# Experts in one PSUM bank, and the constants of a two-layer AdaLN kernel in other places of GpSimd's queue

## Chip, cores and metric

One Trainium2 chip, eight NeuronCores, one program on all of them. The metric is the device time in microseconds of the slowest core. Cores 0 to 3 work on batch element 0, cores 4 to 7 on element 1; no core talks to another.

## The reference

Two transformer layers over x of shape (2, 2048, 128), each modulated by a condition vector (shift, scale and gate for the attention and for the feed-forward part). Layer 0 has a causal linear attention with an inner feed-forward of width 512, and then a mixture in which 32 experts choose 8 tokens each. Layer 1 has a causal cosine attention of 8 heads and a mixture of 8 experts with the best two per token. The change lies in the expert choice of layer 0, which is, cut to what matters:

```python
logits = einsum('bsd,ed->bse', x, gate_w) + gate_b         # 32 experts
probs = softmax(logits, axis=-2)                           # over the tokens
vals_t, idx_t = top_k(probs.transpose(0, 2, 1), 8)         # 8 tokens per expert
merged = einsum('bked,bke->bed', tok, vals)                # one row per expert
h = gelu(einsum('bei,eih->beh', concat([merged, 1]), w1))  # w1 (32, 129, 512)
o = einsum('bej,ejo->beo', concat([h, 1]), w2)             # w2 (32, 513, 128)
out = zeros.at[idx].add(o * vals)                          # back to the tokens
```

So each expert sees one merged row: 32 products of a row of 128 with a matrix 128x512, a Gelu, and 32 of a row of 512 with a matrix 512x128.

## The kernel before

The program writes each engine's instruction list out by hand, in blocks for SP (all DMAs), GpSimd (`pool`), ScalarE (`act`), VectorE (`dve`) and TensorE (`pe`). Each engine works its list strictly in order; semaphores order the engines among each other. Tokens are handled in 16 tiles of 128 (`TILES`), in 4 groups (`GROUPS`) of 4 tiles. Every core does all of layer 0 for its batch element; in layer 1 it does a quarter of the queries and tokens.

SP's queue (L495 on) issues the condition, the modulation weights, x, then the small weights in the order of `SMALL` (L452), the biases of the experts B1T and B2T as the last two, then OB (L503), then W1 (32 x 128x512, in four parts), and the second modulation weights. The engines that need a small weight wait for all of them (`ALLW`), OB included. The four parts of W2 follow as the memory that they share with layer 0's temporaries (LATE) comes free. Behind the wait for `s_oe` (L515) stand the loads of layer 1.

GpSimd (L529 on) first clears HALF, IDENT, CAUSAL, the ones column of VX and two small zero pads behind MGTS and HES, and makes IDENT and CAUSAL by affine selects. VectorE and TensorE wait for these (`s_const` 5) before anything else. It then does the power -0.5 of each layer norm (`rsqrt`, L542), the gates, biases and joins. After the last `rsqrt("c")` (L592) stand the memset of VQ (L598, 128x4096; VQ holds the values of layer 1's attention, 32 columns per head with a one behind the 8 values), eight memsets of EIGHT, IDB (L602), the ones column of VQ (L604), EPS, and `gates(MOD1, 1)` (L606, L554 to L565: four operations on 128x256), which need the second modulation (ScalarE, L750). Then come the rsqrts of layer 1 (L608).

VectorE normalises the last group of tokens (L918, called from L1050), adds the gate bias to the logits (L1056), and chooses the tokens (L1058 to L1088): the eight highest logits per expert in four partition groups, small steps on 32 partitions (L1061 to L1080), then the mask and the weights SC (L1088). TensorE transposes the normalised tiles (L1371), makes the logits (L1542), turns SC (L1550) and merges the tokens (L1556 to L1561); VectorE writes the merged columns MGT, one column of 128 per expert (L1097).

The expert stage has 8 rounds (`ROUNDS`) of 4 experts (`COLG`). The four experts of a round run side by side in the four groups of 32 columns of TensorE: the weight operand is 32 columns of MGTS that start at the expert's column (L1580), so row 0 of the 32 output rows is the expert's and the others are rows of other experts, which nobody reads. The output, 4 x 32 rows by 512, goes to bank 2 or 3 in turn. ScalarE copies it to HROW (L762), TensorE turns the four 128x128 parts (L1572, `turn_rows`, one round late), VectorE adds the bias and takes the one column in 32 that counts (L1106). After the eighth, ScalarE does one Gelu (L764) into HE, and 128 products of 128 columns follow (L1594; an fp32 product is two instructions in the profile) into two banks, each expert its own 128 columns. ScalarE copies the two banks (L766), TensorE turns eight 128x128 blocks (L1600), VectorE adds the bias and repeats the 32 columns four times (OT, L1110), TensorE turns it back (L1603), VectorE multiplies by the gate (OE, L1114), and TensorE spreads the rows over the tokens (L1614). The columns of the second modulation are turned in front of that (L1607, L1366) and copied by VectorE (L1117, MODC). ScalarE loads its Sqrt table behind the expert stage and fills SPREAD (L773).

The product of W1:

```python
m = pe.matmul(BANK[2 + i % 2][32 * j:32 * (j + 1), :], MGTS[:, e:e + 32], W1[:, e, :],
              start=True, stop=True)                       # L1580
```

## Time and profile before

| | |
|---|---|
| median of 3 runs | 337.25 us (333.02, 337.25, 337.98) |
| profiled execution | 337.9 us |
| its span, core 7 (slowest) | 336.2 us |
| spans of all cores | 328.2 to 336.2 us |
| TensorE busy | 259.1 us, 77% of the span |
| VectorE busy | 204.3 us, 61% |
| ScalarE busy | 162.9 us, 48% |
| GpSimd busy | 133.9 us, 40% |

The time of an execution is a little longer than the span from its first to its last instruction. Engine names in the rows are PE (TensorE), PEld (its weight loads), DVE (VectorE), ACT (ScalarE), POOL (GpSimd), SP. PEclk is the clock that TensorE was granted, as a share of 2.4 GHz: 1.00 is full speed, 0.50 is 1.2 GHz.

### The profile page before, as it was taken

How to read it: one execution, taken by the hardware profiler on the slowest of the kernel's cores; microseconds unless marked ns; L12 is line 12 of the kernel's file. 1: busy time of each engine (PE TensorE's matmuls, PEld its weight loads, DVE VectorE, ACT ScalarE, POOL GpSimd, SP SyncE). 2: the span in 40 equal slices, each digit the busy share in tenths (PEclk: the TensorE clock that was granted, in tenths of full speed). 3: DMA queues.
4: the chain of work that ended last, by engine and by line, in shares of the span. 5: the costliest groups of instructions: out<-in, count | busy, mean ns of one | idle time of the engine just before them, and what ended most of it. 6: DMA issues, size and time to landing. Idle time of an engine off the chain costs nothing.

```text
span 336.2 us, 4981 instructions; the slowest of 8 cores (328.2 to 336.2 us)
## 1 busy us (share of the span) xinstructions
PE 259.1 (77%) x1699; PEld 167.0 (50%) x1699; DVE 204.3 (61%) x629; ACT 162.9 (48%) x295; POOL 133.9 (40%) x138
## 2 busy tenths in 40 slices
PE   1266779899972169983567769888779999999994
PEld 1144555546431043673556642323356777777782
DVE  1989674467435820007977575888476456675575
ACT  3265442235432223240475868988523645455651
POOL 1333924343406400002323004767531556896562
PEclk9999896999997558986555666888867888889999
DMA  6799900004349900007100000545300000000000
GB/s 163 194 319 331 312 10 0 2 0 143 107 149 275 298 29 2 2 2 149 55 0 3 0 0 19 145 142 169 96 0 0 0 2 1 1 0 2 0 3 31
DMA packets 9417, 26.52 MB, mean 79 GB/s; under 512 B 1904, under 2 KB 4656, under 8 KB 8368
## 3 DMA queue, kind: packets, MB, share of 16 engines
q1 hardware_dynamic: 9392, 26.20, 26.0%
q8 instruction: 14, 0.23, 0.3%
q14 instruction: 11, 0.09, 0.1%
HBM read 25.93 MB, written 0.26 MB: 78 GB/s over the span
## 4 chain that ended last, share of the span: by engine, by line
PE 56%; DVE 22%; ACT 10%; issue 4%; SPq 3%; POOL 2%; DMA 1%; DVEq 0%; ACTq 0%; POOLq 0%
PE pair L1767 15%; PE pair L1778 7%; PE pair L1471 5%; PE pair L1480 4%; DVE PROB L1228 4%; PE pair L1702 4%; DVE STATS L899 3%; PE pair L1580 3%; ACT PROB L840 3%; POOL RSTD L544 2%; PE pair L1594 2%; SPq L502 2%; PE pair L1452 2%; ACT KQS L782 2%; DVE MV L908 2%
## 5 line engine op out<-in xcount | busy, mean ns | idle before, releaser
L544 POOL TENSOR_TENSOR RSTD<-VAR,HALF 128x4 f32<-128x4 f32 x25 | 26.3, 1054 | 118.0 <-DVE VAR L913 117.8
L634 POOL TENSOR_TENSOR SCRATCH<-PROB,VQ 128x512 f32<-128x512 f32 x32 | 44.3, 1396 | 29.9 <-DVE HPART L1338 21.4
L1767 PE MATMUL pair<-FTPART,WPART 128*128 128x512 f32 x192 | 54.6, 427 | 0.4 <-DVE RL L1284 0.4
L1767 PEld LDWEIGHTS pair<-FTPART,WPART 128*128 128x128 f32 x192 | 40.1, 211 | 9.2 <-issue 1.3
L616 POOL TENSOR_TENSOR WPART<-WG,WPART 128x512 fp32r<-128x512 f32 x24 | 31.4, 1333 | 32.9 <-DVE WPART L1251 32.9
L1331 DVE TENSOR_TENSOR PROB<-pair,PROB 128x512 f32<-128x512 f32 x32 | 22.1, 692 | 27.9 <-PE pair L1767 27.9
L840 ACT ACTIVATE PROB<-pair 128x1024 f32<-128x1024 f32 x34 | 32.6, 1025 | 6.9 <-PE pair L1702 5.1
L864 ACT ACTIVATE PROB<-pair 128x512 f32<-128x512 f32 x32 | 19.2, 599 | 30.8 <-PE pair L1767 30.8
L1778 PE MATMUL pair<-HPART,WPART 128*128 128x512 f32 x96 | 29.0, 422 | 1.3 <-DVE HPART L1338 1.3
L1338 DVE TENSOR_TENSOR HPART<-SCRATCH,HPART 128x512 fp32r<-128x512 f32 x32 | 26.7, 848 | 0.0
L1228 DVE TENSOR_TENSOR PROB<-PROB,MASK 128x128 f32<-128x128 f32 (+1 forms) x34 | 21.6, 659 | 7.9 <-ACT PROB L840 7.8
L1702 PE MATMUL pair<-PROB,VQ 128*32 128x512 f32 (+15 forms) x256 | 22.7, 474 | 4.7 <-DVE PROB L1228 4.5
L1778 PEld LDWEIGHTS pair<-HPART,WPART 128*128 128x128 f32 x96 | 18.7, 203 | 7.5 <-DVE HPART L1338 2.8
L872 ACT ACTIVATE HPART<-SCRATCH 128x512 fp32r<-128x512 f32 x32 | 19.7, 626 | 1.9 <-POOL SCRATCH L634 1.1
L704 ACT ACTIVATE LATE<-pair,COLS 128x512 f32<-128x512 f32 x16 | 11.0, 688 | 16.8 <-PE pair L1471 16.8
L1471 PE MATMUL pair<-LATE,F1W 128*128 128x512 f32 x32 | 17.1, 670 | 0.7 <-ACT LATE L724 0.7
L1702 PEld LDWEIGHTS pair<-PROB,VQ 128*32 128x32 f32 x256 | 7.1, 119 | 17.2 <-DVE PROB L1228 8.5
L1637 PE MATMUL pair<-WQKV,FT 128*128 128x128 f32 x32 | 11.3, 454 | 5.3 <-ACT FT L787 3.3
L1480 PE MATMUL pair<-LATE,F2W 128*128 128x512 f32 x32 | 14.4, 592 | 0.0
L1687 PE MATMUL pair<-SCRATCH,KPAIR 64*128 64x512 bf16 (+15 forms) x128 | 13.4, 331 | 0.6 <-ACT PROB L840 0.6
L1623 PE MATMUL pair<-IDENT,ZA 128*128 128x128 f32 x16 | 4.4, 429 | 9.8 <-ACT ZA L647 9.8
L647 ACT ACTIVATE ZA<-H,SHIFT,RSTD 128x128 f32<-128x128 f32 x16 | 6.6, 480 | 11.1 <-issue 8.4
(253 smaller groups left out, 482.6 us busy)
## 6 DMA issues: line engine op xcount, KB each, us to landing
W<-in_w SPq DMA_DIRECT2D x4, 2048.0 KB, 20.5
LATE<-in_w SPq DMA_DIRECT2D x4, 2048.0 KB, 9.7
WG<-in_wg SPq DMA_DIRECT2D x8, 256.0 KB, 2.9
WG<-in_wu SPq DMA_DIRECT2D x8, 256.0 KB, 3.4
WG<-in_wd SPq DMA_DIRECT2D x8, 256.0 KB, 5.0
X<-in_x SPq DMA_DIRECT2D x4, 256.0 KB, 6.1
WMOD<-in_wmod SPq DMA_DIRECT2D x2, 384.0 KB, 17.3
F1W<-in_f1w SPq DMA_DIRECT2D x1, 256.0 KB, 3.8
```

What stands on the lines that cost most here:

```text
L544: rstd = pool.tensor_tensor(RSTD[:, g, :], VAR[:, g, :], HALF[:, :], ALU.pow)
L616: i = pool.tensor_tensor(WPART[1][:, m % RING, k, :], WG[:, m % 2, k, :], WPART[0][:, m % RING, k, :], ALU.subtract)
L634: pool.tensor_tensor(HW[:, n % WEIGHTED, :], HS[:, n % HIDDEN, :], CWB[:, n // FC, :], ALU.mult).then_inc(s_wt, 1)
L840: act.activation(PROB[:, u % 4], PAIRS[u % 3][:, :, :], ACT.Exp, scale=SIM_SCALE).then_inc(s_p, 1)
L1228: dve.tensor_tensor(first, first, mask, ALU.mult).then_inc(s_pm, 1)
L1331: dve.tensor_tensor(HS[:, n % HIDDEN, :], BANK[3 + n % 3], SILU[:, n % 2, :], ALU.mult).then_inc(s_hs, 1)
L1338: dve.tensor_tensor(HPART[1][:, k % HALVED, :], HW[:, k % WEIGHTED, :], HPART[0][:, k % HALVED, :], ALU.subtract).then_inc(s_hlo, 1)
L1471: pe.matmul(BANK[2 + c % 2], F1W[:, P * c:P * (c + 1)], XNT[:, GW * g:GW * (g + 1)], start=True, stop=True).then_inc(s_f1, 1)
L1480: i = pe.matmul(BANK[5], F2W[:, c, :], GH[:, g % 2, c, :], start=(c == 0), stop=(c == FC - 1))
L1702: i = pe.matmul(BANK[6 + q][32 * h:32 * (h + 1), GW - w:GW], VQ[:, kt, QH * q + h, :], PROB[:, u % 4, bank, at:at + w], start=(kt == 0), s ...
L1767: i = pe.matmul(BANK[3 * k + n % 3], WPART[w][:, m % RING, k, P * c:P * (c + 1)], FTPART[f][:, :], start=(step == 0), stop=(step == 2))
L1778: i = pe.matmul(BANK[7], WPART[w][:, m % RING, 2, P * c:P * (c + 1)], HPART[f][:, n % HALVED, :], start=(n == 0 and step == 0), stop=(n == ...
```

## The change

VQ is cleared at the start of GpSimd's list, and the expert stage keeps its columns in it: in every 32 numbers of VQ, the number at position 7 may hold a value and all the others are zero. MGT and HE are written with this step of 32. A window of 32 columns that starts `7 - i` after the start of block n then has the value of block n as its column i, and zeros beside it. With such a window as weights the expert of round i fills row i of its 32 output rows and adds zero to the others, so all eight rounds accumulate in one bank, and the same for W2. One copy, one turn and one addition serve all experts. B2 comes from the host in the layout of the rows, 128x128 with zeros in the rows without an expert, and a product with REORDER (a matrix of zeros and ones, built by four VectorE copies out of IDENT) brings the rows into the order of experts, four times below each other. In layer 1 the values of the attention overwrite positions 0 to 7.

In GpSimd's list, the two pads go, the memset of VQ moves ahead of the first `rsqrt`; `gates(MOD1, 1)` moves behind a wait for `s_mgt` (the merged columns), EIGHT, IDB and EPS follow, and the ones column waits for `s_eo` (the last W2 product). The modulation columns move in TensorE's list from behind the expert stage to between W1 and the turn of its rows, with their wait for the gates (`s_mod` 4); the wait for `s_gates` moves behind them. VectorE copies MODC before it adds the bias of W1.

```diff
-                 (B1T[:, :], "b1"), (B2T[:, :], "b2")]
+                 (B1T[:, :], "b1"), (B2R[:, :], "b2")]
...
+        STEPPED = VQ[:, :, :, ROUNDS - 1].rearrange("p t h -> p (t h)")
+        WINDOWS = VQ[:, :, :, :].rearrange("p t h r -> p (t h r)")
+        MGT = STEPPED[:, 0:E0]
+        HE = STEPPED.rearrange("p (i j c) -> p c j i", i=ROUNDS, j=COLG)
+        def window(n, i):
+            return WINDOWS[:, 32 * n + ROUNDS - 1 - i:32 * (n + 1) + ROUNDS - 1 - i]
...
-            pool.memset(MGTS[:, E0:], 0.0).then_inc(s_const, 1)
-            pool.memset(HES[:, E0 * FC:], 0.0).then_inc(s_const, 1)
             pool.affine_select(out=CAUSAL[:, :], ...
+            pool.memset(VQ[:, :, :, :], 0.0).then_inc(s_zero, 1)
...
-            pool.memset(VQ[:, :, :, :], 0.0).then_inc(s_zero, 1)
+            pool.wait_ge(s_mgt, 1)
+            gates(MOD1, 1)
             for e in range(E1):
                 pool.memset(EIGHT[:, e:e + 1], float(e)).then_inc(s_const, 1)
-            pool.wait_ge(s_const, 5)
+            pool.wait_ge(s_const, 3)
             pool.tensor_copy(IDB[:, :], IDENT[:, :]).then_inc(s_const, 1)
-            pool.wait_ge(s_zero, 4)
+            pool.memset(EPS[:, :], L2_EPS).then_inc(s_const, 1)
+            pool.wait_ge(s_eo, 1)
             pool.memset(VQ[:, :, :, DH:DH + 1], 1.0).then_inc(s_const, 1)
-            pool.memset(EPS[:, :], L2_EPS).then_inc(s_const, 1)
-            gates(MOD1, 1)
...
-            for i in range(ROUNDS):
-                act.wait_ge(s_eh, i + 1)
-                if i >= 2:
-                    act.wait_ge(s_ehtr, i - 1)
-                act.activation(HROW[:, i % 2, :], BANK[2 + i % 2], ACT.Copy).then_inc(s_hrow, 1)
-            act.wait_ge(s_hpre, ROUNDS)
-            act.activation(HE, HPRE[:, :], ACT.Gelu).then_inc(s_he, 1)
-            act.wait_ge(s_eo, 1)
-            act.activation(OROW, PAIRS[0]..., ACT.Copy).then_inc(s_hrow, 1)
+            act.wait_ge(s_eh, 1)
+            act.activation(HROW, BANK[2], ACT.Copy).then_inc(s_hrow, 1)
+            act.wait_ge(s_hpre, 1)
+            act.activation(HE, HPRE[:, :].rearrange("p (c j i) -> p c j i", c=FC, j=COLG), ACT.Gelu).then_inc(s_he, 1)
...
+            dve.wait_ge(s_zero, 4)
             dve.scalar_tensor_tensor(out=MGT, in0=BANK[4][:, 0:E0], ...
             masks()
...
+            reordered = IDENT[:, :].rearrange("p (j r) -> p r j", j=COLG)[:, 0:ROUNDS, :]
+            for g in range(GROUPS):
+                i = dve.tensor_copy(REORDER[:, g, :].rearrange("p (i j) -> p i j", j=COLG), reordered)
+            i.then_inc(s_reorder, 1)
+            dve.wait_ge(s_modt, 2)
+            dve.tensor_copy(MODC[:, :], ...).then_inc(s_modc, 1)
+            dve.wait_ge(s_ehtr, 1)
+            turned = BANK[6].rearrange("p (c j r) -> p c j r", c=FC, j=COLG)[:, :, :, 0:ROUNDS]
+            dve.tensor_tensor(HPRE..., turned, B1T..., ALU.add).then_inc(s_hpre, 1)
+            dve.wait_ge(s_eo, 1)
+            dve.tensor_tensor(OROW[:, :], BANK[0][:, 0:P], B2R[:, :], ALU.add).then_inc(s_orow, 1)
             dve.wait_ge(s_otr, 1)
             dve.wait_ge(s_mod, 4)
             dve.tensor_tensor(OE[:, :], BANK[2][:, 0:P], MOD[:, GB, :], ALU.mult).then_inc(s_oe, 1)
...
-            pe.wait_ge(s_gates, 2)
...
             for i in range(ROUNDS):
-                if i >= 2:
-                    pe.wait_ge(s_hrow, i - 1)
                 for j in range(COLG):
                     e = COLG * i + j
-                    m = pe.matmul(BANK[2 + i % 2]..., MGTS[:, e:e + 32], W1[:, e, :], start=True, stop=True)
-                m.then_inc(s_eh, 1)
-                if i:
-                    turn_rows(i - 1)
-            turn_rows(ROUNDS - 1)
+                    m = pe.matmul(BANK[2][32 * j:32 * (j + 1), :], window(e, i), W1[:, e, :],
+                                  start=(i == 0), stop=(i == ROUNDS - 1), skip_group_check=True)
+            m.then_inc(s_eh, 1)
+            pe.wait_ge(s_mod, 4)
+            modulation_columns(MOD1, BANK[5], (CB, SB, GB))
+            pe.wait_ge(s_gates, 2)
+            pe.wait_ge(s_hrow, 1)
+            for c in range(FC):
+                m = pe.transpose(BANK[6][:, P * c:P * (c + 1)], HROW[:, P * c:P * (c + 1)], IDENT[:, :])
+            m.then_inc(s_ehtr, 1)
...
-                            m = pe.matmul(PAIRS[0][32 * j:32 * (j + 1), i // 4, ...], HES[:, n:n + 32],
-                                          W2[:, COLG * i + j, c, :], start=(c == 0), stop=(c == FC - 1), ...)
+                            m = pe.matmul(BANK[0][32 * j:32 * (j + 1), 0:P], window(n, i), W2[:, COLG * i + j, c, :],
+                                          start=(i + c == 0), stop=(i == ROUNDS - 1 and c == FC - 1), ...)
             m.then_inc(s_eo, 1)
...
+            pe.wait_ge(s_reorder, 1)
+            pe.wait_ge(s_orow, 1)
+            pe.matmul(BANK[2][:, 0:P], REORDER..., OROW[:, :], start=True, stop=True).then_inc(s_otr, 1)
```

The waits for `s_const` of VectorE, ScalarE and TensorE count two fewer. HROW is now 128x512, B2R, OROW and REORDER are new tiles of 128x128, MGTS, HES, B2T and OT are gone. Of the lists of instructions, what the diff leaves out on VectorE is the eight additions of 128x16 and the addition OT, and on TensorE `turn_rows`, the eight transposes of OROW, the one of OT and the old place of the modulation columns.

## Rows read from the trace of the kernel before

**Rows 1.** Span and mean granted clock of three cores.

```profile
core 0: 330.9 us, clock 0.866
...
core 4: 330.1 us, clock 0.864
...
core 7: 336.2 us, clock 0.813
```

**Rows 2.** Timeline of core 7: start us, us, engine, line, operation, tiles.

```profile
72.83 1.11 DVE L918 TENSOR_SCALAR Z<-LATE,MV,RSTD 128x128 f32<-128x128 f32 x4
...
101.56 3.51 POOL L598 MEMSET VQ<- 128x4096 f32 x1
101.65 4.43 DVE L918 TENSOR_SCALAR VX<-X,MV,RSTD 128x128 f32<-128x128 f32 x4 [1.12 <-POOL RSTD L544]
...
105.58 0.41 POOL L604 MEMSET VQ<- 128x128 f32 x1
...
106.13 1.12 PE L1371 MATMUL pair<-IDENT,VX 128*128 128x128 f32 x4 [6.70 <-DVE VX L918]
```

**Rows 3.** Timeline of core 7 in the choice of tokens.

```profile
110.93 1.08 POOL L558 TENSOR_SCALAR Z<-MOD 128x256 f32<-128x256 f32 x1 [4.93 <-ACT Z L664]
...
111.63 1.23 DVE L1061 COPY CAND<-GTOP 32x8 f32<-32x8 f32 x4
...
113.99 0.72 POOL L565 TENSOR_TENSOR MOD<-Z 128x256 f32<-128x256 f32 x1
114.02 0.73 DVE L1074 TENSOR_SCALAR LEFT<-LEFT 32x32 f32<-32x32 f32 x1
...
115.00 0.75 DVE L1080 COPY KEPTG<-KEPT 32x9 f32<-32x9 f32 x4
```

**Rows 4.** Timeline of core 1, one step of the choice.

```profile
114.03 0.20 DVE L1074 TENSOR_SCALAR LEFT<-LEFT 32x32 f32<-32x32 f32 x1
```

**Rows 5.** Chain that ended last, core 7, expert stage: start us, us, what.

```profile
124.33 3.64 PE pair L1580 x16
...
137.78 0.61 ACT KTOK L762
...
138.43 0.67 PE pair L1572 x4
...
139.34 0.32 ACT HES L764
...
139.70 7.78 PE pair L1594 x256
...
147.51 1.03 ACT Z L766
...
149.90 0.30 DVE OT L1110
...
150.25 0.35 PE pair L1603
...
151.00 1.36 PE pair L1614 x11
```

**Rows 6.** Timeline of core 0, first two rounds of W1.

```profile
125.84 1.92 PE L1580 MATMUL pair<-W,MGTS 128*32 128x512 f32 x16 [0.63 <-DVE MGTS L1097]
```

**Rows 7.** Windows of core 7: us, busy by engine, PEclk, DMA share, GB/s.

```profile
104.50:106.10 1.60, 0.00 (x0) 0.00 (x0) 1.57 (x4) 0.00 (x0) 1.50 (x12) 0.51 1.03 236
124.30:128.00 3.70, 3.67 (x17) 0.69 (x18) 0.77 (x4) 0.60 (x1) 0.00 (x0) 0.50 0.00 0
...
256.00:300.00 44.00, 44.00 (x158) 33.34 (x157) 26.70 (x36) 23.48 (x42) 28.58 (x21) 0.81 0.00 1
```

**Rows 8.** Timeline of core 7, VectorE's first two operations.

```profile
1.99 0.37 DVE L877 TENSOR_REDUCE QUARTERS<-IDENT 128x32 f32<-128x128 f32 x1 [1.99 <-POOL CAUSAL L539]
...
6.51 0.30 DVE L879 COPY CROW<-CSIL 128x256 f32<-128x256 f32 x1 [4.16 <-ACT CSIL L642]
```

**Rows 9.** Chain that ended last, core 7, the start.

```profile
11.02 4.84 DMA OB<-in_o_b
```

More of the change, by code:

```diff
@@ L210, in build @@
             FOURS = sb0("FOURS", [P, P])
[L211 removed]
             B1T = sb0("B1T", [P, E0 * FC])
[L213 to L215 removed]
+            B2R = sb0("B2R", [P, P])
+            OROW = sb0("OROW", [P, P])
+            REORDER = sb0("REORDER", [P, GROUPS, E0])
         l1 = ExitStack()
@@ L1818, in layout @@
     w1, w2 = a["L0_ffn_w1"], a["L0_ffn_w2"]
+    b2 = np.zeros((COLG, P // COLG, P), np.float32)
+    b2[:, :ROUNDS] = w2[:, FF, :].reshape(ROUNDS, COLG, P).transpose(1, 0, 2)
     return {
```

60 lines of the change are left out of this document (14 added, 46 removed).

## The prediction

> **What bounds the kernel now.** I read the cores first. The slowest, core 7, has a span of 336.2 us; core 0 has 330.9 us, at a mean granted clock of 0.866 against 0.813 [rows 1]. The profiled execution took 337.9 us, 0.65 us above the median of 337.25, so a sum made on this execution carries over to the median unchanged. What follows is worked out on core 7.
>
> No engine bounds the span; a chain does, and the change touches it between 101 and 151 us. The timeline of the last normalisation before the experts shows the first step: L918 writes four 128x128 pieces and takes 4.43 us, from 101.65 us, while GpSimd's memset of VQ (L598, 128x4096) runs from 101.56 for 3.51 us. Four such pieces into Z take 1.11 us elsewhere [rows 2]. The reader should see that the two start together, and that TensorE's transposes (L1371) start only when L918 is through, after 6.70 us without work.
>
> In the choice of tokens the small steps of VectorE are the chain. L1061 (four copies of 32x8) takes 1.23 us and L1080 (four of 32x9) 0.75; L1074 takes 0.73 us, and ends at 114.75, just after GpSimd's last gate operation L565 ends at 114.71 [rows 3]. On core 1, where no gate operation runs at that moment, the same L1074 takes 0.20 us [rows 4].
>
> In the expert stage the chain of waits is TensorE alone from 124.33 to 139.70 us (W1, with eight turns of four transposes between the rounds), again to 147.48 (W2), and then a ladder of ScalarE copy, eight transposes, VectorE, transpose, VectorE, until the spreading product L1614 starts at 151.00 [rows 5].
>
> **The change, part by part.**
>
> 1. *The memset of VQ leaves L918.* GpSimd then has nothing to do between its rsqrt and the choice. L918 falls from 4.43 to 1.11 us: 3.32 us saved [rows 2]. The mechanism is that the memset and VectorE's tensor_scalar exclude each other; what is late next is L1371, which waits for nothing else. At its new place, behind the affine selects that end at 1.99 us, the memset would end near 5.5 us. VectorE's first copy (L879) starts at 6.51 us, since it waits for a DMA through ScalarE [rows 8]. Cover 1.0 us, cost 0; were it gone, the first modulation would slip by what is missing, though the chain of the start runs through the DMA of OB, not through it. GpSimd's first rsqrt is later still.
>
> 2. *The gates of the second layer leave the choice.* They are L558 to L565, 110.93 to 114.71 us [rows 3]. L1061 falls to the 0.75 us of L1080 (0.48 saved), L1074 from 0.73 to 0.20 (0.53), L1066 and the waits between some 0.15 (my estimate; it has the same form as L1074). Together 1.15 us, bounds 0.5 (only L1074) and 1.3. At the new place they start when the chosen tokens are merged and take the same 3.8 us. The product waits for them only in front of the modulation columns, which come after all W1 rounds, 9.4 us later: 5.6 us of cover, cost 0. Behind the waiting POOL instruction are queued the constants EIGHT, IDB, EPS, the ones column and the rsqrts of the second layer; the first rsqrt is wanted behind the spreading product, some 15 us later. If the gates were late, every microsecond would be one of the chain, as the columns stand in TensorE's queue ahead of the transposes.
>
> 3. *W1 in one bank.* Before: 124.33 to 139.70, 15.37 us. After, line by line: the first two rounds at half clock 3.64 us as now [rows 5]; six more at full clock. Core 0 ran its first two rounds at full clock with no turn between them in 1.92 us, 0.96 a round [rows 6], so 5.76. Then one ScalarE copy of the bank 0.61, four transposes 0.67, one VectorE addition of 128x128 (as L1110) 0.30, the Gelu 0.32, and five handovers of 0.02 to 0.05 us, 0.15. Sum 11.45: 3.92 us saved. The modulation columns (three transposes, about 0.6 us or less, less than the copy and its handovers) lie beside the ScalarE copy, and the copy of MODC and the four REORDER copies lie in VectorE's idle time. The zeros around each value cost nothing: 32 weight columns are loaded per product before and after. Accumulating in one bank instead of writing two in turn has no row of its own here; the nearest are the W2 products, which add four times into the same cells without a gap (256 instructions in 7.78 us, 0.030 each [rows 5]). Bounds: 0, and 0.3 us (one matmul's latency each round, 8 x 0.04). I take 0, by the W2 row. The strided stores of MGT and HE are of 32 and 128 elements per partition: 0 to 0.2 us, taken as 0.
>
> 4. *W2 and the tail.* W2 keeps its 256 instructions and 7.78 us. The tail was 147.48 to 151.00, 3.52 us. After: VectorE adds the bias out of the bank 0.30, one product with REORDER as L1603 0.35, the gate product 0.30, four handovers 0.16: 1.11. Saved 2.41 us. The ones of VQ (0.41 us in GpSimd, L604 [rows 2]) are now released by the same semaphore as the bias addition. The trace has no tensor_tensor of VectorE under a memset, so the bounds are 0 and 0.41 us; I take 0, because the bias addition reads its first operand from PSUM and the operations held in the rows so far are copies and tensor_scalars. The Trainium skill, SBUF — State Buffer, section Who interferes with whom, says that a VectorE instruction with at most one SBUF input, outside the two-port modes, does not contend with GpSimd; by that rule this add costs 0, and by the upper bound the time would be 326.6.
>
> 5. *The start.* The bias array grows from 16 to 64 KB, one DMA ahead of OB, whose landing (4.84 us from 11.02) is on the chain [rows 9]. At the 236 GB/s of a stretch with all DMA engines busy [rows 7] 48 KB are 0.2 us: -0.2, bounds 0 (the landing is latency) and -0.4.
>
> 6. *The clock.* On core 7 TensorE idles from 99.43 (6.70 before 106.13 [rows 2]), and the granted clock is 0.51, half, from 104.5 us on [rows 7]. L1371 takes 1.12 us there; the same four transposes take 0.67 at full clock [rows 5]. With 3.32 us less idle time it starts at 102.8, before the fall: +0.45 us. The gate-logit product behind it (four groups of 512 columns, in form a W1 round: 1.82 at half clock, 0.96 at full [rows 5, 6]) may still get the full clock too: another 0.9, taken as 0. The clock is still 0.50 until 128.0 us, 3.7 us into the W1 rounds, and full by the later transposes [rows 5, 7], so I assume two half-clock rounds again. Bounds: -0.9 (one half-clock round more) and +1.7 (none at all, as on core 0 [rows 6]).
>
> Sum: 3.32 + 1.15 + 3.92 + 2.41 - 0.2 + 0.45 = 11.05, 11.1 us. 337.9 - 11.1 = 326.8 for this execution, 337.25 - 11.1 = **326.2 us** for the median. Everything behind 151 us hangs on the spreading product, the loads of the second layer too (SP's queue waits for the gate product), and shifts with it; no instruction behind it is changed.
>
> **The rivals.**
>
> *A. The reduced clock of core 7 lasts longer or takes more cores.* Core 7 is at 0.81 from 256 to 300 us [rows 7], and is 5.3 us behind core 0 in the end [rows 1]. If the reduced stretch covers the now denser expert stage too, W1 costs 5.76 x 0.23 = 1.3 us more and the ladder some 0.3: 326.2 + 1.6 = 327.8. For it: the stage has fewer pauses. Against: core 0 runs the same work at full clock. The Trainium skill, TensorE: Matmul & The Clock Gate, section Seeing it yourself, states that a third core of a die with dense matmuls takes the whole die to 13/16; the 0.81 of the rows is that ratio, while core 4 of the same die has a mean of 0.864 and so did not share it [rows 1]; the trace agrees with the ratio and not with the reach. By that rule a denser stage speaks for this rival.
>
> *B. The reduced clock ends sooner or does not come.* Then cores like core 0 set the end: 330.9 - 11.1 + 1.7 = 321.5 us. For it: the lowest of the three runs before was 333.02, 4.2 below the median.
>
> *C. The long L918 has another cause* (the W2 transfer runs beside it). Then 3.32 and 0.45 are not gained: 330.0. Against: its end follows the memset's end, and elsewhere L918 is short.
>
> *D. Slower than before: the clock stays at half through the expert stage.* Place: from the first W1 round. If the activity that raised it came partly from the transposes that go, the rounds cost 8 x 1.82 = 14.6 instead of 9.4 (5.2 more), the four transposes 0.5, W2 at most twice its 7.78 (7.8 more), the first steps of L1614 0.8 (1.36 at 0.81 becomes 2.2). Sum 14.3, over the 11.1 gained: 340.4 us. Each microsecond spent at half clock costs half of it, so the sign turns only if the half clock lasts some 22 us longer than now, to about the end of W2. Against: between 124.3 and 128 us TensorE did W1 rounds and nothing else, and then the clock rose [rows 7].
>
> **How the numbers follow.** Forecast 0.70, A 0.10, B 0.12, C 0.03, D 0.03, 0.02 for what I don't see. Low end: B with the logit product at full clock, 321.5 - 0.9 = 320.6, rounded to 320.5. High end: C plus the unfavourable bounds of the start and the tail, 330.0 + 0.1 + 0.4 = 330.5. A measurement of this kernel can tell about 2 per cent, 6.7 us, from no change. Forecast, A and B and nearly all of C are faster by more than that (below 330.5): 0.93. D and the rest are within 2 per cent: 0.06. Slower by over 2 per cent: 0.01.
>
> **What would show it.** Right: L918's last four take 1.1 us together; the memset of VQ runs near 2 us; L1061 and L1074 near 0.75 and 0.20; the eight rounds of W1 follow each other without a transpose, in about 9.4 us on a core that starts at half clock; from the first W1 product to the first W2 product 11.4 us; from the last W2 product to the spreading product 1.1, which starts near 140 us. Wrong: a VectorE wait for GpSimd in that stretch, a TensorE wait for the gates, rounds over 1.0 us at full clock, an L918 of over 3 us, or the same shift at 140 us and a smaller one at the end, which would put the loss into the clock of the second layer.

## The result and the profile after

The changed kernel took 321.36 us, median of four executions (320.01 to 322.00). The kernel before took 336.51 us on the same chip, so the ratio is 0.9605, with a 95% interval from 0.9519 to 0.9691: 3.9% faster. Measured a second time it was 321.93 us against 337.02 (ratio 0.9653, interval 0.9579 to 0.9728). The forecast was 326.2 us, with a range of 320.5 to 330.5, so the result lies 4.8 us under the forecast and just above the low end. Many executions of the kernel before have one or more cores at a mean granted clock of about 0.81 and are some 4 us longer, while the ratios leave most of those out.

The cores of the changed kernel, to be set beside [rows 1]:

```profile
core 0: 318.8 us, clock 0.866
core 1: 318.1 us, clock 0.837
...
core 5: 319.9 us, clock 0.861
core 6: 316.9 us, clock 0.869
core 7: 317.3 us, clock 0.876
```

Core 0 went from 330.9 to 318.8 us at the same mean clock of 0.866, 12.1 less; of these only 7.9 lie between L918 and the spreading product, since its W1 began at full clock before [rows 6]. Core 7 went from 336.2 to 317.3, 18.9 less, and from 0.813 to 0.876. No core is at 0.81, and they end within 3 us of each other.

The timeline of core 5, the slowest (start us, us, engine, line, operation). L919 is the L918 of before:

```profile
1.91 3.51 POOL L546 MEMSET VQ<- 128x4096 f32 x1
...
6.97 0.29 DVE L880 COPY CROW<-CSIL 128x256 f32<-128x256 f32 x1 [4.60 <-ACT CSIL L648]
...
102.89 1.11 DVE L919 TENSOR_SCALAR VX<-X,MV,RSTD 128x128 f32<-128x128 f32 x4 [1.12 <-POOL RSTD L550]
...
104.06 0.82 PE L1372 MATMUL pair<-IDENT,VX 128*128 128x128 f32 x4 [3.39 <-DVE VX L919]
...
109.26 0.68 DVE L1062 COPY CAND<-GTOP 32x8 f32<-32x8 f32 x4
...
110.96 0.17 DVE L1075 TENSOR_SCALAR LEFT<-LEFT 32x32 f32<-32x32 f32 x1
...
111.38 0.75 DVE L1081 COPY KEPTG<-KEPT 32x9 f32<-32x9 f32 x4
...
120.73 9.11 PE L1569 MATMUL pair<-W,VQ 128*32 128x512 f32 x64 [0.65 <-DVE VQ L1099]
120.77 1.25 POOL L564 TENSOR_SCALAR Z<-MOD 128x256 f32<-128x256 f32 x1 [17.91 <-DVE VQ L1099]
...
124.00 0.72 POOL L571 TENSOR_TENSOR MOD<-Z 128x256 f32<-128x256 f32 x1
...
129.78 0.55 PE L1367 MATMUL pair<-IDENT,MOD 128*128 128x128 f32 x3
129.98 0.60 ACT L765 ACTIVATE KTOK<-pair 128x512 f32<-128x512 f32 x1 [12.27 <-PE pair L1569]
...
130.72 0.63 PE L1577 MATMUL pair<-IDENT,KTOK 128*128 128x128 f32 x4 [0.40 <-ACT KTOK L765]
131.39 0.37 DVE L1112 TENSOR_TENSOR SCRATCH<-pair,B1T 128x128 f32<-128x128 f32 x1 [0.87 <-PE pair L1577]
131.79 0.41 ACT L767 ACTIVATE VQ<-SCRATCH 128x128 f32<-128x128 f32 x1 [1.21 <-DVE SCRATCH L1112]
...
132.26 7.19 PE L1587 MATMUL pair<-LATE,VQ 128*32 128x128 f32 x256 [0.91 <-ACT VQ L767]
...
139.52 0.29 DVE L1115 TENSOR_TENSOR OROW<-pair,B2R 128x128 f32<-128x128 f32 x1 [7.76 <-PE pair L1587]
139.54 0.32 POOL L612 MEMSET VQ<- 128x128 f32 x1 [14.31 <-PE pair L1587]
...
139.96 0.46 PE L1592 MATMUL pair<-OROW,REORDER 128*128 128x128 f32 x2 [0.51 <-DVE OROW L1115]
140.46 0.29 DVE L1118 TENSOR_TENSOR OE<-pair,MOD 128x128 f32<-128x128 f32 x1 [0.64 <-PE pair L1592]
...
140.80 2.82 PE L1600 MATMUL pair<-OE,SCRATCH 32*128 32x128 f32 x32 [0.38 <-DVE OE L1118]
```

The reader should see four things. The memset of VQ now ends at 5.42 us, 1.5 us ahead of VectorE's first copy. L919 takes 1.11 us where L918 took 4.43 [rows 2], and L1062 and L1075 are down to 0.68 and 0.17 [rows 3]. The 64 products of W1 have no turns between them, and the gates end at 124.72, five microseconds before the modulation columns want them. From W2's end (139.45) to the spreading product (140.80) it is 1.35 us; the memset of the ones starts 0.02 us behind the bias addition and runs beside it, and the addition still takes 0.29.

TensorE's clock stands in the windows of the same core (us, busy by engine, PEclk, DMA share, GB/s), as in [rows 7]:

```profile
102.00:104.00 2.00, 0.00 (x0) 0.00 (x0) 1.11 (x4) 0.00 (x0) 0.85 (x1) 1.00 1.00 319
...
120.70:124.70 4.00, 3.97 (x20) 0.99 (x24) 1.35 (x8) 0.00 (x0) 3.63 (x6) 0.50 0.00 0
124.70:129.80 5.10, 5.10 (x49) 1.23 (x41) 0.00 (x0) 0.00 (x0) 0.53 (x11) 0.98 0.00 0
```

The first row holds L919, with the DMA engines busy all the time. The clock is half (1.2 GHz) for the first four microseconds of W1, and full (2.4 GHz) behind them.

Means over the eight cores of the profiled executions, read from the timelines of each, us:

```
                               before   after   after, again
start of L918/L919             101.78  102.05  101.92
its four pieces                  4.43    1.11    1.11
their end to the logits' bias    4.04    3.75    3.68
logits' bias to the scores       7.30    6.11    6.11
scores to the first W1 product   6.81    6.88    6.88
first W1 to first W2 product    15.14   11.99   11.74
first W2 to spreading product   10.71    8.54    8.54
spreading product to the end   180.99  177.82  178.34
```

Core by core, L918 to the spreading product fell by 10.05 us on the mean, and by 11.1 on core 7 (49.33 to 38.22). The last row of before holds two cores at the reduced clock (6 and 7, 184.5 and 185.2); its other six have a mean of 179.7. The row above it holds them too (11.27 and 11.28, the other six 10.52).

### The profile page after: what moved, and what is told of

Its sections match the earlier page's. It is cut to its first block, busy times and chain, and to the rows that moved or that the text cites. A ratio compares the mean times of both kernels' runs of the same rounds, so it can differ in the third digit from the quotient of the medians.

```text
span 319.9 us, 4890 instructions; the slowest of 8 cores (316.9 to 319.9 us)
## 1 busy us (share of the span) xinstructions
PE 243.9 (76%) x1664; PEld 157.7 (49%) x1664; DVE 201.7 (63%) x626; ACT 157.7 (49%) x287; POOL 134.9 (42%) x136
## 4 chain that ended last, share of the span: by engine, by line
PE 52%; DVE 21%; ACT 12%; issue 6%; POOL 4%; SPq 3%; DMA 2%; DVEq 0%; ACTq 0%; POOLq 0%
PE pair L1753 12%; PE pair L1764 6%; PE pair L1472 5%; PE pair L1481 4%; ACT PROB L841 3%; DVE STATS L900 3%; DVE PROB L1229 3%; PE pair L1688 3%; PE pair L1569 3%; PE pair L1587 2%; POOL RSTD L550 2%; DMA OB<-in_o_b 2%; PE pair L1453 2%; SPq L509 2%; ACT KQS L783 2%
## 5 line engine op out<-in xcount | busy, mean ns | idle before, releaser
L640 POOL TENSOR_TENSOR SCRATCH<-PROB,VQ 128x512 f32<-128x512 f32 x32 | 45.5, 1436 | 25.3 <-DVE HPART L1339 16.1
L1753 PE MATMUL pair<-FTPART,WPART 128*128 128x512 f32 x192 | 51.2, 406 | 0.4 <-DVE RL L1285 0.4
L1753 PEld LDWEIGHTS pair<-FTPART,WPART 128*128 128x128 f32 x192 | 37.2, 196 | 9.1 <-issue 1.2
L1339 DVE TENSOR_TENSOR HPART<-SCRATCH,HPART 128x512 fp32r<-128x512 f32 x32 | 30.0, 949 | 0.1
L1764 PE MATMUL pair<-HPART,WPART 128*128 128x512 f32 x96 | 27.7, 403 | 2.2 <-DVE HPART L1339 2.1
L1229 DVE TENSOR_TENSOR PROB<-PROB,MASK 128x128 f32<-128x128 f32 (+1 forms) x34 | 20.8, 635 | 6.8 <-ACT PROB L841 6.6
L1688 PE MATMUL pair<-PROB,VQ 128*32 128x512 f32 (+15 forms) x256 | 19.7, 421 | 5.3 <-DVE PROB L1229 5.1
L1764 PEld LDWEIGHTS pair<-HPART,WPART 128*128 128x128 f32 x96 | 17.1, 188 | 9.0 <-DVE HPART L1339 4.7
L1623 PE MATMUL pair<-WQKV,FT 128*128 128x128 f32 x32 | 12.1, 480 | 5.3 <-ACT FT L788 3.3
L1472 PE MATMUL pair<-LATE,F1W 128*128 128x512 f32 x32 | 15.6, 619 | 0.7 <-ACT LATE L730 0.7
```

The lines of the kernel that those rows point to most:

```text
L640: pool.tensor_tensor(HW[:, n % WEIGHTED, :], HS[:, n % HIDDEN, :], CWB[:, n // FC, :], ALU.mult).then_inc(s_wt, 1)
L1229: dve.tensor_tensor(first, first, mask, ALU.mult).then_inc(s_pm, 1)
L1339: dve.tensor_tensor(HPART[1][:, k % HALVED, :], HW[:, k % WEIGHTED, :], HPART[0][:, k % HALVED, :], ALU.subtract).then_inc(s_hlo, 1)
L1472: pe.matmul(BANK[2 + c % 2], F1W[:, P * c:P * (c + 1)], XNT[:, GW * g:GW * (g + 1)], start=True, stop=True).then_inc(s_f1, 1)
L1688: i = pe.matmul(BANK[6 + q][32 * h:32 * (h + 1), GW - w:GW], VQ[:, kt, QH * q + h, :], PROB[:, u % 4, bank, at:at + w], start=(kt == 0), s ...
L1753: i = pe.matmul(BANK[3 * k + n % 3], WPART[w][:, m % RING, k, P * c:P * (c + 1)], FTPART[f][:, :], start=(step == 0), stop=(step == 2))
```

## The experiments

Each kernel was compared with the kernel before on the same chip; in the three comparisons that had a median of 337.02, 337.96 and 336.32 us. "The changed kernel" is its second measurement, 321.93 us, in the first of the three. Where a difference of two kernels is given, it is one of medians. The gates back in the choice, the turns between the rounds, the second run with dense weights and the last kernel were timed on another chip than that, so the 0.7 us between 337.02 and 336.32 is further doubt on their differences.

**The changed kernel again.**

> The changed kernel once more, beside the others on one chip. Theory (the steps of the prediction): on every core some 10 us less than before between the last L918 and the spreading product, whatever the clock behind it. Rival on the further 4 us of the median (clock): the cores at 0.81 of before are an accident of an execution and come to this kernel too. Then some execution here shows a core at a mean clock under 0.83 and a span over 322, and the ratio to before goes to 0.967 (11 of 337). If the reduced stretch belongs to the kernel before, no execution shows it and the ratio stays near 0.955.

321.93 us (321.51 to 326.84, seven executions), ratio 0.9653 (0.9579 to 0.9728). The ratio is near the rival's 0.967, but the cause that the rival named did not show: no execution had a core at a mean clock under 0.839, while six of eleven of the kernel before had one under 0.825. The medians of all executions, 337.02 and 321.93, stand as 1 to 0.955, as the theory had it. From L918 to the spreading product the mean over the cores fell by 10.4 us (48.43 to 38.07), and the longest execution, 326.84 us, had its long core (core 4, 325.1) at 0.858.

**The memset back at its old place.**

```diff
-            pool.memset(VQ[:, :, :, :], 0.0).then_inc(s_zero, 1)   # start
...
+            pool.memset(VQ[:, :, :, :], 0.0).then_inc(s_zero, 1)
             pool.wait_ge(s_mgt, 1)
             gates(MOD1, 1)
```

> The changed kernel with the memset of VQ at its old place, behind the last rsqrt of layer 0; gates and expert stage as changed. Theory (memset and tensor_scalar exclude each other): the last quartet of VX takes 4.4 us instead of 1.1, the whole is 3.3 to 3.8 us slower than the changed kernel. Rival (the long L918 came from the W2 transfer beside it, and the change took it away otherwise): quartet 1.1 us, no difference.

324.58 us, 2.6 over the changed kernel (ratio to before 0.9728, interval 0.9643 to 0.9813). Its timeline:

```profile
103.71 3.51 POOL L603 MEMSET VQ<- 128x4096 f32 x1
103.80 4.08 DVE L919 TENSOR_SCALAR VX<-X,MV,RSTD 128x128 f32<-128x128 f32 x4 [1.12 <-POOL RSTD L549]
...
107.93 1.11 PE L1372 MATMUL pair<-IDENT,VX 128*128 128x128 f32 x4 [6.35 <-DVE VX L919]
```

One moved line brings the long normalisation back: the four pieces end 0.66 us behind the memset (1.01 before). Rival C (another cause, the transfer beside it) falls, since the transfer is there in the changed kernel too, where L919 takes 1.11 us. The two exclude each other. The Trainium skill, SBUF — State Buffer, section Who interferes with whom, describes it as one engine holding a shared pair of ports for its whole instruction, and names tensor_scalar among the operations that can want that pair; the rows agree (4.08 us beside the memset, 1.11 without). The transposes behind are at half clock again (1.11 against 0.82). L919 to the logits' bias was 8.12 against 4.79 us, 3.3 more; the time shows 2.6, less than the 3.3 to 3.8 expected. One of six executions took 338.58 us, with all four cores of a die at 0.78 to 0.81.

**The gates back in the choice.**

```diff
-            pool.wait_ge(s_mgt, 1)
             gates(MOD1, 1)
```

> The changed kernel with the gates of the second layer back in front of the wait for the merged tokens, the memset of VQ staying at the start. My theory: gates and small operations of VectorE exclude each other wherever they meet. With the memset gone from the queue the gates start earlier in the choice, as soon as the modulation pieces are there (near 107 us), so they meet other operations than before: the choice (from the logits' bias addition to the scores) 0.5 to 1.5 us longer than in the changed kernel, and in all 322.0 to 323.3 against some 321.7. Rival (only strided copies and the one long scalar operation are held, which now run alone): no change, 321.7 and a choice within 0.2 us of the changed kernel's 6.11 plus 4.87 us.

324.47 us, 2.5 over the changed kernel (ratio 0.9673, interval 0.9615 to 0.9731), and over the 322.0 to 323.3 expected. Two of seven executions had cores under 0.825 and took 332.31 and 340.89 us. The timeline of core 0:

```profile
104.93 1.08 POOL L564 TENSOR_SCALAR Z<-MOD 128x256 f32<-128x256 f32 x1 [6.00 <-ACT Z L669]
105.64 1.22 DVE L1061 COPY CAND<-GTOP 32x8 f32<-32x8 f32 x4
...
107.00 0.85 POOL L568 TENSOR_SCALAR Z<-Z 128x256 f32<-128x256 f32 x1 [0.15 <-POOL Z L565]
...
107.12 0.30 DVE L1066 TENSOR_SCALAR KEPT<-TOP 32x4 f32<-32x4 f32 x1
...
108.00 0.72 POOL L571 TENSOR_TENSOR MOD<-Z 128x256 f32<-128x256 f32 x1
108.03 0.97 DVE L1074 TENSOR_SCALAR LEFT<-LEFT 32x32 f32<-32x32 f32 x1
```

A step of 0.17 us takes 0.97 when it starts 0.03 us behind a GpSimd operation. On other cores L1080 catches it instead (1.52 to 1.61 against 0.75). The choice took 7.53 us on the mean, 1.42 more than the changed kernel's 6.11, so the theory holds for the choice and the rival (no change) falls. That is more than the 1.19 of before, because without the memset the gates start earlier and meet more of these steps. Another microsecond of the 2.5 is in no stretch that I can name.

**Both back: the new stage alone.** Both edits together.

> The changed kernel with memset and gates both at their old places: the expert stage in one bank alone. Theory: the sum splits into 4.9 us for GpSimd's queue (3.3 memset, 1.2 gates, 0.4 clock) and 6.3 us for the one bank (3.9 W1, 2.4 tail), so this is 4.9 us slower than the changed kernel and 6 us faster than before on undisturbed cores. Rival: the parts overlap (what one gives, the other no longer can), and this is within 2 us of the changed kernel.

327.48 us, 5.6 over the changed kernel (ratio 0.9810, interval 0.9742 to 0.9879), where 4.9 were expected, against 2.6 and 2.5 for the two alone. The stretches were 8.12 us (normalisation and logits) and 7.54 (choice): the two effects add, and the rival (within 2 us of the changed kernel) falls.

**The queue's part alone: the old stage with memset and gates moved.**

```diff
+            pool.memset(VQ[:, :, :, :], 0.0).then_inc(s_zero, 1)   # start
...
-            gates(MOD1, 1)
...
+            pool.wait_ge(s_mgt, 1)
+            gates(MOD1, 1)
```

> The kernel before with only GpSimd's queue changed: memset of VQ behind the affine selects, gates behind the merged columns. Theory: 4.5 to 5 us faster than before in the stretch up to the first W1 product, nothing later. The columns of the modulation come after the expert stage here, so the late gates have 20 us of cover. Rival: the early memset costs at the start what it gives later: then L918 starts 3 us later on every core than in the kernel before and the whole is unchanged. On the clock: if the reduced 0.81 comes from the long pauses of the kernel before, it should come here too, since the expert stage is as before.

332.53 us, ratio 0.9880 with an interval from 0.9730 to 1.003: by its time it can't be told from no change. Its trace is plain: from L918 to the first W1 product 4.8 us less than before, the stage itself unchanged (15.08 and 10.52). L918 starts at 102.16 us on the mean for 101.78 before, so the rival (the early memset costs 3 us at the start) falls. Three of its six executions had cores below 0.825 (333.49 to 335.98), the other three took 328.42, 331.07 and 331.58.

**An earlier start.** The arrays of later stages land on a semaphore of their own, behind OB in SP's queue.

```diff
-            for ap, name in SMALL:
+            for ap, name in SMALL[:EARLY]:
                 sp.dma_start(ap, d[name]).then_inc(s_w, 16)
             sp.dma_start(OB[:, :], d["o_b"].partition_broadcast(P)).then_inc(s_w, 16)
+            for ap, name in SMALL[EARLY:]:
+                sp.dma_start(ap, d[name]).then_inc(s_late, 16)
```

> The changed kernel with the DMA of OB issued ahead of the six small loads F1W, F2W, GTW, PLACE, B1T and B2R, which get a semaphore of their own. Theory (the landing of OB is on the chain of the start, as step 5 took it): OB is issued 2.8 us earlier, everything behind the first attention input 2 to 2.8 us earlier, the whole 2 to 2.8 us faster than the changed kernel. Rival: the landing is set by the bytes ahead of it on the DMA engines and the second norm is late anyway; then under 0.5 us.

320.49 us, 1.4 under the changed kernel, where 2 to 2.8 were expected (ratio 0.9588, interval 0.9469 to 0.9708); L919 started at 100.31 us, 1.6 to 1.7 earlier. The first copy of ScalarE that waits for OB's landing started at 13.4 us on the mean of the cores, against 16.9 with the large bias array ahead of it and 16.7 in the kernel before. So OB's landing was on the chain, but of the 3.5 us only half arrive at L919; the chain of the start now runs through the landing of X (7.15 us from 1.70).

**Filler products while TensorE waits.** Three products of 128x512 into a free bank ahead of L1372, five behind the logits. Nobody reads them.

```diff
+                for _ in range(n):
+                    pe.matmul(BANK[5], IDENT[:, :], X[:, 0:GT, :].rearrange("p t d -> p (t d)"), start=True, stop=True)
...
+            busy(5)
             pe.wait_ge(s_expl, 1)
```

> The changed kernel with eight extra fp32 products of 128x512 into a bank that is free then, whose result nobody reads: three behind the second modulation, five behind the gate logits, where TensorE is idle for 3.4 and 5.4 us. Theory (what the expert stage still loses is half clock: on core 5 the first 4 us of W1 and the turns and merges before it ran at 0.50): the clock stays full from the logits to the end of W2; logits 0.9 us less, turn, merge and gate products 1.7 less, W1 1.9 less: 4 to 5 us faster than the changed kernel. Rival 1: the filler does not hold the clock, then no gain, and up to 1 us lost where a filler at half clock (1.7 us each) outlasts the pause. Rival 2: more work per time brings the 0.81 clock, then some cores end 5 us later.

321.15 us (ratio 0.9604, interval 0.9470 to 0.9738), 0.8 us under the changed kernel and 1.8 less by the stretches of the trace, where 4 to 5 were expected. The windows of core 1 show why:

```profile
105.70:110.20 4.50, 4.50 (x14) 1.81 (x10) 3.92 (x18) 1.71 (x9) 0.00 (x0) 1.00 0.94 291
111.20:113.50 2.30, 0.96 (x6) 0.63 (x6) 1.40 (x3) 0.12 (x1) 0.00 (x0) 1.00 0.96 292
114.00:118.00 4.00, 2.81 (x36) 2.21 (x36) 0.99 (x5) 1.28 (x1) 0.00 (x0) 0.54 0.73 262
```

The clock was full through the logits, and from L919 to their bias it was 3.83 us, not 4.79. But on core 1 the fillers ended at 110.2, and at about 114 the clock fell all the same; on the other cores it fell between 110 and 116. Only core 4 had it full again when W1 began, and there the way to W2 took 9.48 us, against 11 to 12.4 on the others. So the fillers do hold the clock up while they run, and eight of them in these two pauses do not hold it up to W1.

**Turns between the rounds again, in one bank.**

```diff
                                   start=(i == 0), stop=(i == ROUNDS - 1), skip_group_check=True)
+                if i != ROUNDS - 1:
+                    for c in range(FC):
+                        pe.transpose(BANK[3][:, P * c:P * (c + 1)], CAUSAL[:, :], IDENT[:, :])
```

> The changed kernel with four unused transposes of 128x128 between one round of W1 and the next (seven turns), as the kernel before had them, still all rounds in one bank and nobody waiting for the transposes. The prediction charged a turn at its 0.56 to 0.59 us and a round at 0.96. The changed kernel's rounds took 0.86 us at full clock without turns, where the kernel before had 0.99 to 1.00 between its turns. Theory A (the change between products on a quarter of the array and full-width transposes costs a drain each way): rounds of 0.97 to 1.0 and turns of 0.55 to 0.6 at full clock again, so from the first W1 product to the first W2 product about 3.8 to 4.8 us more than in the changed kernel (11.7 to 12.0), near 16; in all 325.5 to 326.5 against some 321.7. Theory B (the longer rounds of before came from the two banks in turn or from what ScalarE did beside them): rounds of 0.86 and turns of 0.5, so 3.5 us more at most. On the reduced clock: its weights are the slices with one column in 32 that is not zero, so no execution should show a core with a mean clock near 0.81.

326.76 us (four executions), ratio 0.9786 (0.9720 to 0.9853), 4.8 over the changed kernel; from W1 to W2 16.65 us, 4.9 more, both a little above what was expected. The timeline of core 1:

```profile
128.84 1.06 PE L1569 MATMUL pair<-W,VQ 128*32 128x512 f32 x8
129.84 0.66 PE L1575 MATMUL pair<-IDENT,CAUSAL 128*128 128x128 f32 x4
130.43 1.07 PE L1569 MATMUL pair<-W,VQ 128*32 128x512 f32 x8
131.42 0.66 PE L1575 MATMUL pair<-IDENT,CAUSAL 128*128 128x128 f32 x4
132.01 1.06 PE L1569 MATMUL pair<-W,VQ 128*32 128x512 f32 x8
```

Round and turn follow each other every 1.58 us: 1.00 for the round and 0.59 for the turn, by their starts. Without turns the rounds come every 0.86. Theory B falls, as there is one bank and nothing for ScalarE to do beside the rounds, and the rounds are at 1.00 all the same: each turn makes a round 0.14 us longer beside its own 0.59. That this is a drain at the change, as theory A has it, is not seen by itself in the rows. The Trainium skill, TensorEngine Tiling (Array Packing), section Key Properties, says that changing the tiling mode drains the engine; the 0.14 us for the two changes of a turn agree with that, but full-width weights are loaded there too.

**The old stage with zeros beside its weights.** As "the queue's part alone", but each weight slice is one column of values and 31 of zeros, as in the changed kernel, and not a slide along the dense MGT and HE. Only one result row of each product is read, as in the kernel before, so this changes what the other rows hold.

```diff
-MGTS[:, e:e + 32], W1[:, e, :],
+WINDOWS[:, 32 * e:32 * (e + 1)], W1[:, e, :],
...
-HES[:, n:n + 32], W2[
+WINDOWS[:, 32 * n:32 * (n + 1)], W2[
```

> The kernel e4 (expert stage of before: two banks in turn, eight turns, late ladder) with one difference: the 32 weight columns of each W1 and W2 product are the expert's column and 31 zero columns, instead of the expert's and 31 columns of others. Same instructions, same results, same timeline expected: fastest executions as e4 (about 331). Question is the reduced clock (cores at a mean of 0.80 to 0.83): before showed it in 7 of 12 executions so far, e4 in 3 of 6, the kernels with one bank in 1 of 23. Theory (it is the current of the multiplications with dense weights, and zeros draw less): here in at most one of six. Rival (it is the structure of the old stage): in about half.

328.92 us (326.88 to 330.25), ratio 0.9825 (0.9702 to 0.9947). The stage ran in the same time (15.48 and 10.53 us), with the same products and turns. None of six executions had a core below 0.83, where its twin with dense neighbours had three of six, and the kernel before, on the same chip in the same comparison, eight of ten.

**The new stage with dense weights.** Both expert products take slices of the residual stream as weights, so the experts' output is left out.

```diff
-window(e, i), W1[:, e, :],
+X[:, e % TILES, 32 * (i % 4):32 * (i % 4 + 1)], W1[:, e, :],
...
-window(n, i), W2[:, COLG * i + j, c, :],
+X[:, n % TILES, 32 * (n // 32):32 * (n // 32 + 1)], W2[:, COLG * i + j, c, :],
```

> The changed kernel with dense numbers as weights of the W1 and W2 products (32 columns of X instead of the windows with 31 zeros), so the experts' result is left out. Timeline as the changed kernel. Theory (dense weights bring the reduced clock): some executions with cores at a mean of 0.80 to 0.83 and 4 to 6 us longer, in about half of them. Rival (structure): as the changed kernel, one in twenty.

> The changed kernel with dense slices of the residual stream as weights of both expert products again (so the experts' output is left out). Two of six executions showed cores at a mean clock of 0.80 to 0.81 in the first run of it, against one of 35 for kernels whose expert weights are zero in 31 of 32 columns. Theory A (dense weight operands in a run of products at full rate bring the reduced clock): 1 to 4 of 6 executions with a core under 0.83, those at 327 to 330 us, the others at 321 to 323. Rival (two of six was chance, and the clock does not depend on the weights): none, or the same share in the other kernels of this job.

323.17 and 322.95 us (ratios 0.9640, interval 0.9462 to 0.9817, and 0.9665, 0.9606 to 0.9724). Two of six and one of six executions had cores at 0.80 to 0.82; they took 328.70, 329.74 and 327.53 us, the other nine 320.31 to 324.81.

Where the reduced clock begins can be read from the kept trace of the kernel before. Windows of core 7 (as in [rows 7]):

```profile
142.00:144.00 2.00, 2.00 (x83) 2.00 (x79) 0.00 (x0) 0.00 (x0) 0.00 (x0) 1.00 0.03 8
144.00:147.50 3.50, 3.45 (x108) 3.14 (x97) 0.00 (x0) 0.00 (x0) 0.00 (x0) 0.82 0.02 5
147.50:151.00 3.50, 2.03 (x13) 1.49 (x13) 0.58 (x2) 3.44 (x4) 0.00 (x0) 0.81 0.00 0
```

The clock is full until 144 us and falls to 0.81 in the middle of the W2 products, 4.3 us after they began (139.70 [rows 5]). On core 6 it falls at the same moment. After that it is at 0.81 or at half on both cores until 300 us, and no other core of any kept trace has a long stretch at 0.81. So on these two cores the expert stage is where it starts, while most of the time it costs is lost in the second layer. No execution with a reduced clock was traced for the kernels with dense or with zero weights.

Counting executions in which some core's mean clock was below 0.825:

```
kernel before, three comparisons                20 of 32
old stage, memset and gates moved                3 of 6
old stage, zeros beside the weights              0 of 6
one bank, one column in 32 not zero              3 of 52
one bank, dense weights                          3 of 12
```

The 52 are those of the changed kernel (11), of the memset, the gates and both back (19), of the early start, the two filler kernels and the turns (22); its three are one with the memset back and two with the gates back, none is among the 33 with both moved. One execution of the last kernel below (325.57 us, cores at 0.85 and 0.833 where the others have 0.88 to 0.90) is not counted by that limit. The 20 have a median of 337.97 us, the other 12 of the kernel before 333.7. Were the weights without influence on the old stage, none of six out of 44 executions with 23 such ones would come up once in 130 draws (against its twin alone, once in 11; against the kernel before in the same comparison, where it was eight of ten, once in some 290). That the zeros keep the clock up there is well supported, if executions are independent of each other. For the new stage, three of 12 against three of 52 would come up once in 14 draws, which settles nothing. And three of 12 is well under 20 of 32, so dense weights are not all of it: what else the old stage does for the reduced clock stays open. Pauses ahead of the stage may have a part in the new one, since its three executions all have the longer ones (by chance alone that would come up once in 23); but the old stage kept its reduced clock with the short ones (three of six).

**Earlier start and more fillers together.** The two edits above, with six fillers behind the logits and one in each of three later pauses (behind the sums, the transposes of the scores and the merge).

```diff
+            busy(6)
             pe.wait_ge(s_expl, 1)
...
+            busy(1)
             pe.wait_ge(s_sc, 1)
...
+            busy(1)
             pe.wait_ge(s_st, 1)
...
+            busy(1)
             pe.wait_ge(s_mgt, 1)
```

> The earlier start (the arrays of later stages landing on a semaphore of their own) together with filler products of 128x512 on TensorE while it waits for the choice of tokens: three before the transposes of the last normalisation, six after the gate logits, and one in each of three later pauses (behind the sums, behind the transposes of the scores, behind the merge), where the earlier filler run had three and five only and the clock fell at 113.8 us on seven of eight cores. Theory: what decides is that TensorE is busy up to the merge; the clock then stays full, the eight rounds of W1 take 0.86 each from the start, and from the first W1 product to the first W2 product about 9.5 us on all cores, not 11.3 to 12; 1.5 us gained by the earlier start, 2 by the clock in the expert stage and 1 in the logits and transposes, less up to 0.5 for fillers in the way: 317.0 to 318.5. Rival (the gaps between the fillers still let the clock fall): the expert stage as before, 319.5 to 320.5.

315.95 us (five executions from 315.08 to 316.21, one of 325.57), ratio 0.9446 with an interval from 0.9400 to 0.9491. It beats both kernels: 5.5% under the kernel before, 6.0 us under the changed one, and 1 us under the low end of what was expected. Core 1:

```profile
101.55 0.66 PE L1377 MATMUL pair<-IDENT,VX 128*128 128x128 f32 x4 [0.82 <-DVE VX L924]
103.07 1.07 PE L1556 MATMUL pair<-LATE,GTW 128*32 128x512 f32 x8 [0.87 <-ACT LATE L730]
104.07 5.42 PE L1514 MATMUL pair<-X,IDENT 128*128 128x512 f32 x12
109.49 0.38 PE L1562 MATMUL pair<-ESUM,FOURS 128*128 128x1 f32 x2
...
112.51 1.09 PE L1573 MATMUL pair<-VX,SCRATCH 128*32 128x129 f32 x32
...
115.71 7.07 PE L1586 MATMUL pair<-W,VQ 128*32 128x512 f32 x64
```

Every product is at full clock (L1514 are the six fillers behind the logits): L1556 takes 1.07 us (1.93 in the changed kernel), the merge L1573 1.09 (1.95), W1 7.07. The stretches say where the 6.0 us are (means against the changed kernel's second trace): start 1.65, up to the logits' bias 0.96, scores to W1 1.42, W1 to W2 2.26 (9.48 on all eight cores). Of the expected terms the one of the merge was missing.

## Why the prediction was right, and where it was not

1. *The memset leaves L918*: right, 3.32 us, and shown by the kernel that puts it back. At the start it costs nothing, as the memset ended 1.5 us ahead of VectorE's first copy.

2. *The gates leave the choice*: 1.15 us forecast, 1.19 measured (7.30 to 6.11), through the steps named. At the new place they were done five microseconds early.

3. *W1 in one bank*: 3.92 forecast, 3.15 and 3.40 measured as a mean over cores. On core 5 the stage takes 11.53 us where 11.45 were added up, but two errors meet in that. The round was taken as 0.96 us and is 0.86, 0.6 in favour over six rounds, because 1.92 over two rounds holds the pipe's filling. The half clock lasted 4 us there and not two rounds, and the steps behind the last product take 2.4 us for 2.05: the addition and the Gelu 0.37 and 0.41 for 0.30 and 0.32, and their handovers. Most other cores stay at half clock longer (the means are 11.99 and 11.74), and the kernel before was at full clock early on some, as core 0 [rows 6]; so its mean was 15.14, not 15.37.

4. *The tail*: 2.41 forecast, 1.98 measured on the cores not at the reduced clock (10.52 to 8.54). 1.35 us stand where 1.11 were added up: the product with REORDER takes 0.46, not the 0.35 of L1603, and the handovers 0.3. That the ones memset costs the bias addition nothing was right. W2 itself was taken as 7.78 us from core 7, which was at 0.82 in the second half of it, and is 7.19 at full clock.

5. *The start*: -0.2 forecast; OB landed 0.25 us later on the mean (16.67 to 16.92) and L919 began 0.14 to 0.27 later. Cores differ by more than a microsecond in it, so the size rests on means of eight.

6. *The clock of transposes and logits*: 0.45 forecast, about 0.3 measured (4.04 to 3.75 and 3.68). The logits stayed at half clock on most cores.

The sum of the terms was 11.1 us. The medians of executions without a core below 0.825 fell from 333.7 (12 executions) to 321.8 (11), 11.9 us. That the two are so near is in part luck. Between L918 and the spreading product the mean over the cores fell by 10.05, a microsecond less than the sum; that core 7 itself shows the 11.1 comes from the reduced clock, which cost it 0.76 us there before (11.28 from W2 to the spreading product, 10.52 on the cores without it). Some 1.4 to 1.9 us lie behind the spreading product, where the prediction expected nothing. The traces place them without explaining them: with the old stage and the early queue that stretch took 179.8 and, with zeros beside the weights, 179.2, as before (179.7); with the new stage its mean is between 177.2 and 179.2 in every kernel. The cause is open.

What failed is the step between sum and time: "337.9 - 11.1", with the clock of core 7 left as it was. Executions of the kernel before with cores at 0.81 take 4.3 us more at the median, and they lift its median over all 32 by 3.4 us (337.1 for 333.7), while the changed kernel had none in eleven. That is rival B, whose 321.5 us was the better number, though not step by step: it starts from core 0, whose stretch up to the spreading product fell by 7.9 us and not 11.1, and which made up 3.7 behind it. It got 0.12 with the spread of the runs as its only support, since the reduced clock was taken as something that befalls a kernel, and not as something that its weights can bring about. Rival A had a mechanism, but for the other direction: it asked how dense the stage is in time, while the change made it sparse in values. The Trainium skill, TensorE: Matmul & The Clock Gate, section Seeing it yourself, says beside the rule quoted for A that the limit follows the current, and that all-zero operands don't trip it. The counts agree in kind (0 of 6 against 23 of 38), and show it for weights that are zero in 31 of 32 columns of one stage. How much of the 3.4 us the zeros give in the new stage, and how much its shorter and different work, is not shown.

Rival D fell: the clock rose within W1 on every core. C fell by the memset experiment.

## What to carry to other kernels

When a median holds executions at a reduced clock, ask what in the changed part feeds it, values as well as pauses, before the old median is used as the base of a sum. A long GpSimd operation belongs where VectorE has nothing short on the chain: moving one memset and four gates was worth 5.6 us in the changed kernel, about as much as the rebuilt stage (6.2, from 333.7 to 327.48). And where TensorE waits for the other engines ahead of a dense stage, price a few unread products in the gaps. Here eight that ended 8 us ahead of it bought about 1 us, and twelve that reached up to it some 4.6 (by subtraction of the 1.4 of the earlier start).

## What the hardware showed that I had not expected

- The reduced clock depends on weight values in a stage that takes some 26 of 336 us: 0 of 6 executions with zeros beside the values, 23 of 38 with dense neighbours, at the same instructions in the stage. In the kept trace it began in the W2 products of that stage, on cores 6 and 7 at the same moment (144 us), and left core 4 of the same die at a mean of 0.864 [rows 1].
- A turn of full-width transposes between rounds of products on 32 weight columns costs 0.14 us beyond its own 0.59, whether the rounds go to one bank or to two.
- A VectorE step of 0.17 us can take 0.97 when it starts 0.03 us behind a GpSimd operation of 0.72, and a copy of four pieces 1.6 instead of 0.75.
- The clock fell to half in the choice although TensorE had been at full clock with 8 filler products until 110.2 us: from 114 to 118 us it was 0.54. With four more fillers, three of them in the short pauses behind, it was 1.00 from 100 to 124 us on all eight cores, past the end of W1 (122.8 us on core 1).
